# Fused slot attention, experts and mLSTM on one core: routed experts joined to the last block, four more early shared units, expert loop from slot 23

## What was changed

The bodies of the routed experts' block become functions, and the last block calls them first on each engine. The end of that block and the clearing of its semaphores go. `sync` issues the loads of the later weights once the last group is multiplied. TensorE waits for the last group's output copy before unit 1, which uses the same banks.

Slots 0 to 3 of the last block hold four shared units instead of three. The unit that stood ahead of slot 0 is now a part of this rule.

The expert loop starts at slot 23 instead of 17. The slots 17 to 22 then hold attention alone, and the program has 39 slots instead of 33. All 16 chunks of the experts use four hidden banks and two sum banks, where the first six had two and one.

Some pieces stand elsewhere in a slot. In the expert loop `expert_down` follows `expert_up` directly, the score rows are turned at step 8 instead of 3, and the output is added one step earlier.

```diff
-        clear_retired()
-        with nc.Block() as block:
-            @block.sync
-            def _(sp):
...
+        def routed_sync(sp):
...
+        for _ in range(2):
+            phase.pop().close()
...
-        end_phase(2)
...
-        EXPERT = CHUNKS + 1
-        EARLY_UNITS = PER_SLOT * ARGUED
+        EXPERT = CHUNKS + VALUED
+        FULLER = 4
+        EARLY_UNITS = PER_SLOT * ARGUED + FULLER
         N_SLOTS = EXPERT + CHUNKS
-        PREPARED = 3 * JS // PER_SLOT + 1
+        PREPARED = 3 * JS // PER_SLOT
...
-        OUT, SPREAD = 3, 4
+        OUT, SPREAD = 2, 4
...
+        def place_of(s, r):
+
+            return PER_SLOT * s + min(s, FULLER) + (s < FULLER) + r
+
         def unit(s, r):
 
-            m = PER_SLOT * s + 1 + r
-            return m if 0 <= m < UNITS and (r >= 0 or s == 0) else -1
+            m = place_of(s, r)
+            return m if 0 <= m < UNITS and (r >= 0 or s < FULLER) else -1
 
         def down_unit(s, r):
-            m = PER_SLOT * s + r
-            return m if 0 <= m < UNITS else -1
+
+            m = place_of(s, r) - 1
+            return m if 0 <= m < UNITS and (r >= 0 or s < FULLER) else -1
...
             @block.sync
             def _(sp):
+                routed_sync(sp)
+                sp.wait_ge(s_edn, NE * GROUPS)
+                sp.wait_ge(s_eev, NE * GROUPS + 2)
...
-                for c in range(2):
-                    load_ctx(c)
                 sp.wait_ge(s_est[0], 16 * NE * GROUPS)
                 sp.wait_ge(s_est[1], 16 * NE * GROUPS)
                 for c in range(2):
+                    load_ctx(c)
                     load_choices(c)
...
             @block.gpsimd
             def _(pool):
+                routed_gpsimd(pool)
+                pool.wait_ge(s_edn, NE * GROUPS)
...
             @block.tensor
             def _(pe):
+                routed_tensor(pe)
...
+                    if m == 1:
+                        pe.wait_ge(s_eev, NE * GROUPS + 2)
...
                     gate_up(unit(s, -1))
+                    down(down_unit(s, -1))
                     gate_up(unit(s, 0))
...
-                    if group(s, TAIL) >= 0:
-                        turn_rows(group(s, TAIL))
                     if some(turned):
                         turn_ctx(turned)
                     gate_up(unit(s, 1))
+                    if group(s, TAIL) >= 0:
+                        turn_rows(group(s, TAIL))
...
                         expert_up(e, at)
+                        if at >= LAG:
+                            expert_down(e, at - LAG)
+                        elif e > 0:
+                            expert_down(e - 1, KA - LAG + at)
...
-                        if at == 3 and group(s, ROUTED + 1, RC) >= 0:
+                        if at == 8 and group(s, ROUTED + 1, RC) >= 0:
                             turn_scores(group(s, ROUTED + 1, RC))
...
-                        if at >= LAG:
-                            expert_down(e, at - LAG)
-                        elif e > 0:
-                            expert_down(e - 1, KA - LAG + at)
```

More of the change, by code:

```diff
@@ L1105, in expert_pairs_in_turn @@
             body(NE // 2 - 1, False, True)
-        clear_retired()
-        with nc.Block() as block:
-            @block.sync
-            def _(sp):
[L1111 to L1141, removed]
-                        for t in range(2):
[L1143 to L1245, removed]
-                        if not (first and r == 0):
-                            down(n - 1, (r - 1) % KG)
-                        gate_up(n, r, 1)
-                turn(0, 0)
-                expert_pairs_in_turn(pe, two_experts)
-                down(NE * GROUPS - 1, KG - 1)
@@ L1254, in program @@
-        end_phase(2)
+        def routed_sync(sp):
+            for r in range(2, KG):
+                sp.wait_ge(s_xgt, r - 1)
+                sp.wait_ge(s_told, 2 * r - 2)
+                sp.dma_start(xg[r % 2][:], rows(dispatched, r)).then_inc(s_xg[r % 2], 16)
+            for i in range(1, NE // 2):
+                sp.wait_ge(s_edn, KG * i - GROUPS)
+                load_expert(sp, 2 * i, 0)
+                for r in range(KG):
+                    if r == 2:
+                        sp.wait_ge(s_edn, KG * i)
+                        load_expert(sp, 2 * i + 1, 1)
+                    sp.wait_ge(s_xgt, KG * i + r - 1)
+                    sp.wait_ge(s_told, 2 * KG * i + 2 * r - 2)
+                    sp.dma_start(xg[r % 2][:], rows(dispatched, KG * i + r)).then_inc(s_xg[r % 2], 16)
@@ new lines, in routed_gpsimd, with told, two_experts @@
+        def routed_gpsimd(pool):
+            def told(n, r):
+                pool.wait_ge(s_xg[r % 2], 8 * (n - r) + 16 * (r // 2) + 16)
+                nc.gpsimd.tensor_scalar(home[r % GROUPS][:], xg[r % 2][:, :, D], float(FAR), None,
+                                        ALU.add).then_inc(s_told, 1)
+                nc.gpsimd.tensor_copy(part[r % GROUPS][:], xg[r % 2][:, :, D + 1]).then_inc(s_told, 1)
+            def two_experts(i, first, last):
+                for r in range(KG):
+                    n = KG * i + r
+                    if not (last and r == KG - 1):
+                        told(n + 1, (r + 1) % KG)
+                    pool.wait_ge(s_told, 2 * n + 2)
+                    pool.wait_ge(s_eev, n + 3)
+                    for t in range(2):
+                        nc.gpsimd.indirect_dma_start(
+                            out=choice_out,
+                            out_offset=bass.IndirectOffsetOnAxis(ap=home[r % GROUPS][:, t:t + 1], axis=0),
+                            in_=eout[r % 2][:, t, :], in_offset=None, bounds_check=2 * TOKENS - 1,
+                            oob_is_err=False).then_inc(s_est[r % 2], 16)
+            pool.wait_ge(s_blank, 16 * BLANKS)
+            told(0, 0)
+            expert_pairs_in_turn(pool, two_experts)
@@ new lines, in routed_scalar, with turned, two_experts @@
+        def routed_scalar(act):
+            nc.scalar.activation(act_scratch[:, 0:1], gru_b[:, 0:1], ACT.Identity).then_inc(s_xgc, 1)
+            nc.scalar.activation(act_scratch[:, 1:2], gru_b[:, 0:1], ACT.Identity).then_inc(s_xgc, 1)
+            def turned(n, r):
+                act.wait_ge(s_xgt, n + 1)
+                nc.scalar.activation(xgT[r % 2][:], bank_t[r % 2][:, 0:GROUP], ACT.Identity).then_inc(s_xgc, 1)
+            def two_experts(i, first, last):
+                for r in range(KG):
+                    n = KG * i + r
+                    for u in range(2):
+                        act.wait_ge(s_egu, 2 * n + u + 1)
+                        nc.scalar.activation(esilu[u][:], gate_bank[u][:], ACT.Silu).then_inc(s_esi, 1)
+                        if u == 0 and not (last and r == KG - 1):
+                            turned(n + 1, r + 1)
+            turned(0, 0)
+            expert_pairs_in_turn(act, two_experts)
@@ new lines, in routed_vector, with out_copied, two_experts @@
+        def routed_vector(v):
+            nc.vector.memset(credit[:, 2:3], 0.0).then_inc(s_ehi, 2)
+            nc.vector.memset(credit[:, 0:1], 0.0).then_inc(s_eev, 2)
+            def out_copied(n, r, first):
+                if not (first and r < 2):
+                    v.wait_ge(s_est[r % 2], 16 * (n - r) + 32 * (r // 2))
+                v.wait_ge(s_told, 2 * n + 2)
+                v.wait_ge(s_edn, n + 1)
+                nc.vector.tensor_tensor(eout[r % 2][:], down_bank[r % 2][:, 0:GROUP].rearrange("p (t d) -> p t d", t=2),
+                                        part[r % GROUPS][:].unsqueeze(2).to_broadcast([P, 2, D]),
+                                        ALU.mult).then_inc(s_eev, 1)
+            def two_experts(i, first, last):
+                for r in range(KG):
+                    n = KG * i + r
+                    for u in range(2):
+                        v.wait_ge(s_esi, 2 * n + u + 1)
+                        nc.vector.tensor_tensor(ehid[u][r % 2][:].rearrange("p a t -> p (a t)"), up_bank[u][:],
+                                                esilu[u][:], ALU.mult).then_inc(s_ehi, 1)
+                        if u == 0 and r > 0:
+                            out_copied(n - 1, r - 1, first)
+                        if u == 0 and r == 0 and not first:
+                            out_copied(n - 1, KG - 1, False)
+            expert_pairs_in_turn(v, two_experts)
+            out_copied(NE * GROUPS - 1, KG - 1, False)
@@ new lines, in routed_tensor, with turn, gate_up, down @@
+        def routed_tensor(pe):
+            def turn(n, r):
+                pe.wait_ge(s_xg[r % 2], 8 * (n - r) + 16 * (r // 2) + 16)
+                pe.wait_ge(s_xgc, n + 1)
+                for t in range(2):
+                    last = nc.tensor.transpose(bank_t[r % 2][:, t * P:(t + 1) * P], xg[r % 2][:, t, 0:D], identity[:])
+                last.then_inc(s_xgt, 1)
+            def gate_up(n, r, u):
+                pe.wait_ge(s_ehi, 2 * n + u + 1)
+                for w, bank in ((rg, gate_bank), (ru, up_bank)):
+                    for a in range(2):
```

(54 more changed lines are left out.)

## What the kernel has to compute

```python
x = x + _L0_xattn_ref(_layernorm(x), ctx_1024, ...)      # slot attention, 3 GRU iterations
x = x + _L0_ffn_ref(_layernorm(x), ...)                  # 8 routed experts, top 2, and a shared one
x = x + _L1_xattn_ref(_layernorm(x), ctx_1024, ctx_1024, ...)   # mLSTM: q = x, k = v = ctx
x = x + _L1_ffn_ref(_layernorm(x), ...)                  # 8 experts of 176, top 2, and a shared one
return x

# _L0_ffn_ref, after the dispatch of 1280 tokens to each expert
gate = silu(einsum('ech,ehi->eci', xg, rg)); up = einsum('ech,ehi->eci', xg, ru)
eout = einsum('eci,eih->ech', gate * up, rd)
routed = zeros_like(xf).at[dispatch].add(eout * (w * valid)[..., None])
shared = silu(x @ sg) * (x @ su) @ sd                    # 1024 hidden

# _L1_xattn_ref, for each sequence and each of 8 heads of 16
ig = x @ igate_kernel + igate_bias; fg = x @ fgate_kernel + fgate_bias
cs = cumsum(log_sigmoid(fg)); log_D = where(ltr, cs - cs.T, -inf) + ig.T
D = exp(log_D - max(log_D)); C = (q @ (k.T / sqrt(DH))) * D
h = C / (maximum(abs(C.sum(-1)), exp(-max(log_D))) + EPS) @ v
h = h * rsqrt(mean(h * h) + 1e-6)

# _L1_ffn_ref
scores = sigmoid(xf @ gate_w.T); sel = top_k(scores + expert_bias, 2)
h = square(relu((score * x) @ w_up[e].T)); routed = h @ w_down[e].T      # bf16
out = routed + square(relu(xf @ shared_w_up.T)) @ shared_w_down.T
```

## Where the time went without the edit

| what | value |
|---|---|
| median of 3 runs | 1596.38 us (1592.78 to 1601.38) |
| profiled execution, its own time | 1590.5 us |
| its span | 1588.8 us |
| mean granted clock of TensorE | 0.942 |
| PE busy | 1412.9 us, 89% |
| DVE busy | 917.2 us, 58% |
| ACT busy | 765.0 us, 48% |
| POOL busy | 640.9 us, 40% |

### Its profile

One profiled execution on the slowest core, in us unless ns is written; L12 is line 12 of the kernel. 1 busy time (PEld: TensorE's weight loads), 2 busy tenths in 40 slices (PEclk: granted clock), 3 DMA queues, 4 the chain that ended last, 5 costly groups with the idle time before them and its releaser, 6 DMA issues. The chain is left out here.

```text
span 1588.8 us, 31957 instructions
## 1 busy us (share of the span) xinstructions
PE 1412.9 (89%) x11862; PEld 955.0 (60%) x11918; DVE 917.2 (58%) x2499; ACT 765.0 (48%) x2023; POOL 640.9 (40%) x778
## 2 busy tenths in 40 slices
PE   5989999999986999999999996779899969787888
PEld 3545555555554566667988894546566646464555
DVE  5677777777765732232333332445566747777897
ACT  4657666766754222222222221444454546465767
POOL 3133444344324077774444444332665453332200
PEclk9999999999997999999999998989998958797999
DMA  4300100100000710101222212234344254434553
GB/s 125 118 27 16 41 28 15 41 28 21 8 15 8 284 46 23 40 29 27 70 70 82 87 44 70 80 104 139 103 125 131 91 184 153 153 117 175 176 204 121
DMA packets 120346, 135.96 MB, mean 86 GB/s; under 512 B 22216, under 2 KB 90996, under 8 KB 116096
## 3 DMA queue, kind: packets, MB, share of 16 engines
q1 hardware_dynamic: 113536, 123.31, 24.1%
q0 software_dynamic: 6656, 10.61, 2.1%
HBM read 91.73 MB, written 45.30 MB: 86 GB/s over the span
## 5 line engine op out<-in xcount | busy, mean ns | idle before, releaser
L745 PE MATMUL quad<-whhT,hT 128*128 128x384 f32 x384 | 154.8, 527 | 0.0
L1693 POOL TENSOR_TENSOR fac<-ms,minus_half 128x32 f32<-128x32 f32 x16 | 88.0, 5501 | 152.8 <-DVE ms L2053 152.8
L915 POOL DMA_INDIRECT dispatched<-x2R,scatterR x128 | 124.8, 975 | 42.7 <-issue 41.0
L1143 POOL DMA_INDIRECT choice_out<-eout,home x80 | 80.5, 1007 | 131.6 <-DVE eout L1185 116.4
L1025 DVE TENSOR_TENSOR hidden<-quad,silu 128x512 f32<-128x512 f32 x80 | 55.3, 692 | 133.9 <-ACT silu L929 133.6
L1167 ACT ACTIVATE esilu<-quad 128x512 f32<-128x512 f32 x80 | 47.8, 597 | 162.5 <-PE quad L1219 162.5
L929 ACT ACTIVATE silu<-quad 128x512 f32<-128x512 f32 x80 | 47.8, 597 | 161.4 <-PE quad L1068 161.4
L1194 DVE TENSOR_TENSOR ehid<-quad,esilu 128x512 f32<-128x512 f32 x80 | 55.4, 692 | 120.6 <-ACT esilu L1167 120.6
L298 POOL TENSOR_SCALAR rs<-sq_sum 128x4 f32<-128x4 f32 x48 | 12.5, 261 | 251.6 <-ACT squares L393 251.6
L1057 PEld LDWEIGHTS pair_s<-shared_w,hidden 128*128 128x128 f32 x640 | 83.5, 191 | 39.5 <-issue 34.4
L1865 ACT ACTIVATE ct<-quad 128x512 bf16<-128x512 f32 x132 | 75.7, 597 | 37.7 <-PE quad L2337 17.9
(11 more groups left out here) (369 smaller groups left out, 3505.6 us busy)
## 6 DMA issues: line engine op xcount, KB each, us to landing
x2R<-scores_by_expert SPq DMA_DIRECT2D x16, 1024.0 KB, 6.5
choice_out<-clear SPq DMA_DIRECT2D x16, 512.0 KB, 9.2
both<-choice_out SPq DMA_DIRECT2D x16, 512.0 KB, 3.9
x2TR<-scores_by_expert SPq DMA_DIRECT2D x8, 1024.0 KB, 4.9
shared_w<-scores_by_expert SPq DMA_DIRECT2D x8, 1024.0 KB, 5.1
dispatched<-x2TR SPq DMA_DIRECT2D x13, 400.0 KB, 4.5
xg<-dispatched SPq DMA_DIRECT2D x40, 130.0 KB, 2.2
pin<-in_ctx_dram SPq DMA_DIRECT2D x64, 64.0 KB, 2.4
```

Source lines behind the costliest of these rows:

```text
L745: nc.tensor.matmul(gates[:, j, P:4 * P], turned[:, j * P:(j + 1) * P], whhT[:], start=False, stop=False, skip_group_check=True)
L915: nc.gpsimd.indirect_dma_start(out=dispatched, out_offset=bass.IndirectOffsetOnAxis(ap=scatterR[:, k, t:t + 1], axis=0), in_=x2R[:, t, :], ...
L1143: nc.gpsimd.indirect_dma_start(out=choice_out, out_offset=bass.IndirectOffsetOnAxis(ap=home[r % GROUPS][:, t:t + 1], axis=0), in_=eout[r % ...
L1693: nc.gpsimd.tensor_tensor(fac[:].rearrange("p (j h) -> p j h", h=NH), ms[:].rearrange("p (j h) -> p j h", h=NH), minus_half[:, 0:NH].unsqu ...
```

## Timing with the edit

New time over old: 0.9874, so faster.

The changed kernel takes 1576.34 us (median, 1574.23 to 1578.24) against 1595.62 us (1592.78 to 1601.38) for the kernel before. The ratio is 0.9874, with a 95% interval of 0.9844 to 0.9905: it is faster by 1.3%. The profiled execution spans 1572.2 us.

The account below looks back on a forecast made before the run. The prediction named no single bound for the kernel; it counted waits after 960 us, with pure expert chunks at 10.9 us and VectorE busy 18.9 of 20 us. Gains 7 + 7 - 3 + 5 = 16 us gave 1580 us, between 1560 and 1603.

Parts of the forecast that it names:

- The join: From the last scattered rows to the first sum of routed rows: about 7 us of these 20 come back.
- The early units: Slot 15, where GpSimd waited 14.1 us for the last shared chunk: 7 us back, less 3 us for fuller first slots.
- The swap of mixed slots for attention-only slots: Slots 17 to 22 and loop end: 65 us experts, 81 us attention, 8 us gate rows and routing; 154 us as before.
- The strongest way to the other side: Attention-only slots as a chain of waits at 17.4 us each: adds 23 us, for 1603 us; no separate chance given.
- The new order of pieces: Expert loop: steps turned later should save 5 us of stalls.

## Review

### Why the prediction was right in the sum, and which step of it failed

The prediction said 1580 us, between 1560 and 1603 us, and faster. The kernel took 1576.34 us against 1595.62 us. **The main cause is the join of the routed experts' block with the last one.** With the join alone the kernel before went from 1595.88 to 1584.19 us (ratio 0.9942), and the whole change with the blocks apart lost 15 us (1591.46 us). All the rest together brings 4 to 8 us (1595.88 - 1591.46 and 1584.19 - 1576.34). Of it the four early shared units carry their part: with three units in each slot instead of four the whole change took 1582.84 us, 6.5 us more. The move of the expert loop and the new order of pieces add nothing that the times show.

- **The join: 7 us of the 20 us between the last scattered rows and the first sum were forecast; 9 to 12 us came by it alone, and 15 us were lost without it.** The mechanism was right, the size too small. The first sum of routed rows came 19.8 us after the last scatter before, and 8.2 us after it now. The timelines of the engines show why: the sync engine issued its first load at 971.75 us before, when TensorE and GpSimd started the new block too (971.79 and 972.10 us), and at 960.50 us now, under the last scatters. Ten loads of weights stand ahead of the load of the routed rows in both; that load was issued 13.6 us after the last scatter before, and 3.1 us after it now. I had counted only a part of the boundary, and nearly all of it lay on the path.
- **The early units: 7 us less 3 us of cost were forecast, and 6.5 to 8 us net came.** GpSimd had waited 14.1 us in slot 15 for the last shared chunk, with the power of the denominators (5.5 us on GpSimd, once in each slot) behind that wait. With three units a slot in the changed kernel it waited 16.0 us and the power started 9.0 us later than in the changed kernel. The cost in slots 0 to 4 was 3.2 us, as forecast, so the credit was what was too small. It holds inside the changed kernel: the units were not tried in the old order, and the traces leave room for the new order of the first slots having cost a part of what they give (312.3 us from the first sum to the power of slot 16 with three units in the new order, 306.3 to 309.0 us in five traces of the old order).
- **The swap of mixed slots for attention-only slots: forecast even, and it is.** I had put six attention-only slots at 89 us and six more expert chunks at 65 us, against 154 us mixed. They took 91.3 us and 6 x 10.73 = 64.4 us. With only the loop start moved, the kernel before went from 1593.77 to 1594.98 us, ratio 1.0012 (0.9993 to 1.0030). The strongest way to the other side, 17.4 us for each attention-only slot, did not come: they took 91.3 / 6 = 15.2 us with gate rows and routing in it, where I had 89 / 6 = 14.8 us. They did so at a granted clock of 0.61, where the mixed slots before had 0.82; I had not asked what the clock would be.
- **The new order of pieces: this step failed.** I gave 5 us to steps turned later in the expert loop, and had no row for it. From the power of slot 16, just ahead of the place where the expert loop started before, to the end the changed kernel saved 1.9 us in all, no more than single runs of one order differ by (296.7 to 300.4 us in three traces of the old order with the loop from slot 17). That the total was still near 1576 us is luck in part: the join gave more than its 7 us, and made up for the 5 us that did not come. What I had not seen is that the same edit moves VectorE's output add a step earlier and ahead of the attention's residual, and that this alone takes the kernel before from 1593.77 to 1572.99 us (ratio 0.9863). The first six chunks of the old loop have one sum bank, so TensorE can't start the next chunk's down products before VectorE has read the last chunk's sum. That wait was 16.0 us in six passes and became 6.5 us, the six mixed slots went from 153.9 to 137.4 us, and their granted clock from 0.82 to 0.90. The wait stood in the profile of before, and I did not price it.
- **So the change holds a gain that it also throws away.** With its expert loop from slot 17 again, and all else kept, it took 1561.12 us, 15 us less than as it stands. The better order makes the six mixed slots 136.4 us instead of 153.9 us, but the move to slot 23 takes those slots away and pays 91.3 + 64.4 = 155.7 us in their place. My comparison of the swap was right for the old order and wrong for the new one, because both were made in one edit.

The trace shows a price of the wait beyond its own length. A 512-column matmul took 0.38 us ahead of one 2.1 us wait and 0.63 us behind it, where the granted clock had fallen from 1.00 to 0.50, and the attention-only stage has stretches at 0.50 too, the 1.2 GHz level. The Trainium skill, "TensorE: Matmul & The Clock Gate", Part 1, says that the clock gate has two states, full and half, and that it follows how busy the array has been. This case's trace agrees on the two levels, with 0.50 and 1.00 in stretches of 20 us. The busy share of TensorE's records does not tell them apart: it was busy for 18.9 of 20 us at 0.50 (1270 to 1290 us of the changed kernel) and for 18.6 of 20 us at 1.00 (1530 to 1550 us), though a matmul's record is itself longer at the lower level. The Trainium skill, "PSUM — Partial Sum Buffer", in its summary of rules for kernel authors, says to aim matmuls at a different bank while one is read; here the 16 chunks of the changed kernel, with two sum banks, show no such wait, while the six chunks with one bank lost 16.0 us to it in the kernel before.

Three things stay open. The output add was moved by a step and ahead of the residual in one run, and the two were not tried apart. The 9.5 us less wait stand against 21 us less time, 16.5 us of it in the mixed slots; the clock and the shorter waits for the shared relu (20.4 to 9.0 us in these slots) go that way, but how much each gave was not measured. That the add moved earlier gives the gain is shown; that it does so by the length of this wait is not, as with the whole change and its loop from slot 17 TensorE still waited 11.7 us for the add and the mixed slots took 136.4 us. And the four early units were not tried without the new order.

### What to carry to other kernels

Measure a block boundary from the last useful instruction of one block to the first that needs its data, not by what the boundary costs each engine: here it was 19.8 us, of which 11.6 us went when the next block's loads could be issued under the last stores. Before stages are pulled apart to get rid of their collisions, look in the mixed stage for one wait that repeats in each pass and behind which the clock falls, such as an accumulator bank read late by an engine that has other work ahead of the read. One operation moved up was worth 21 us here, about as much as the whole restructuring (19 us), and the restructuring then hid it: changes to an order and to a stage's extent are best timed one by one.

### What the runs showed of the hardware that was not expected

- A wait of 2.1 us on TensorE, in a stage where it is busy 85% of the time, was followed by a matmul of 0.63 us that took 0.38 us ahead of the wait. The granted clock was 1.00 during the wait (1408 to 1410 us), 0.50 from 1412 to 1414 us, when TensorE was busy again, and 1.00 from 1416 us on.
- TensorE ran at a granted clock of 0.50 for 20 us in which its records show it busy for 18.9 us (1270 to 1290 us of the kernel after). So a high busy share of TensorE did not come with the full clock here. Over the six attention-only slots the granted clock was 0.61; in pure expert work (1530 to 1550 us) it was 1.00.
- Between two blocks TensorE stood idle for 10.5 us. With the blocks joined the same matmul, the first of the last block, starts at 959.70 us, right behind the routed experts' last ones.

PE's timeline of the kernel before, at the end of the routed experts:

```profile
960.09 1.16 PE L1230 MATMUL pair_s<-rd,ehid 128*128 128x128 f32 x8 [0.52 <-DVE ehid L1194]
971.79 2.05 PE L2212 MATMUL quad<-x2TR,shared_w 128*128 128x512 f32 x2 [10.54 <-PEq L1108]
```

and of the kernel after:

```profile
958.70 1.16 PE L1223 MATMUL pair_s<-rd,ehid 128*128 128x128 f32 x8 [0.52 <-DVE ehid L1188]
959.70 1.02 PE L2225 MATMUL quad<-x2TR,shared_w 128*128 128x512 f32 x2
```
